# Row maxima on ScalarE's queue, q and k spread in 24 larger DMAs, weights through a ring, another order of work

## What was changed

The DMA of the maxima is issued by ScalarE. The spread copies cover a half of the heads each (128 KB in place of 64 KB), 24 in a stage, and the order of the heads inside the pieces follows. The bounces and the scratch are gone: 29 pieces of weights, each 256 KB or less, go through a ring of six staging buffers, and a third of the first and some of the later low halves are made on GpSimd. The small constants load later. The rank of a step is the length of the longest path from it to the end, with a shift for each kind of step; the assumed length of a step that sends maxima goes from 0.5 to 0.8 us, and that of a spread step is 3.9 us for six copies. The scratch for dynamic DMAs is set to 1024.

```diff
+HALVES = 2
+WIDE = KC // HALVES
+PAIRS = NP // HALVES
+STAGED = 6
+def on_vector(n):
+    return n % 3 != 2 if n < 3 * KC else n > 6 * KC
...
-        for n in range(NG):
+        for n in range(HALVES):
             for u in range(2):
-                add("expand", (g, n, u), "SP", 2.7, [("piece_low", g, 1, u), ("st", b, 4 * n + 3)], landing=2.5)
+                add("expand", (g, n, u), "SP", 3.9, [("piece_low", g, 1, u), ("st", b, PAIRS * (n + 1) - 1)], landing=2.5)
...
-            add("peak_rows", (g, n), "SP", 0.5, [("peak_copy", g, n)], landing=2.2)
+            add("peak_rows", (g, n), "ACT", 0.8, [("peak_copy", g, n)], landing=2.2)
...
-            rank[k] = g * period + first + apart * seen.get(g, 0)
...
+        length *= load.get(engine, 1.0)
+        handed = length + landing + (0.2 if engine == "PE" else 0.15)
+        rank[k] = min([-length] + [rank[u] - handed for u in users[k]] +
+                      ([rank[following[k]] - length] if k in following else []))
+    for k in steps:
+        first, apart = shift.get(k[0], (0.0, 0.0))
+        rank[k] += first + apart * (k[1] if len(k) > 2 else 0)
...
+            def w_load(n):
+                if n >= N_QKV_A + STAGED - 2:
+                    sp.wait_ge(*low_done(n - STAGED))
+                sp.dma_start(pieces[n][1], pieces[n][0])\
+                    .then_inc(piece_in[n] if n < N_QKV_A else stage_in[slot_of(n)], 16)
...
                 if g:
-                    sp.wait_ge(S["st_done"], NP * (g - 1) + 4 * (n + 1))
-                heads = slice(GH * n, GH * (n + 1))
+                    sp.wait_ge(S["st_done"], NP * (g - 1) + PAIRS * (n + 1))
+                heads = slice(WIDE * GH * n, WIDE * GH * (n + 1))
                 for r, piece in enumerate((PIECES_Q, PIECES_K)[u]):
-                    sp.dma_start((qt, kt)[u][r:FENCE:SLOTS, heads, :], pieces_t[:, u, piece, n, :])\
+                    sp.dma_start((qt, kt)[u][r:FENCE:SLOTS, heads, :], pieces_t[:, u, piece, WIDE * n:WIDE * (n + 1), :])\
                         .then_inc(S[f"qk_in{n}"], 16)
...
-            def bounce(m):
-                src, via, _ = matrices[m]
-                sp.dma_start(via, src).then_inc(bounce_done[m], 16)
...
-                if p % 4 == 0:
-                    pe.wait_ge(S[f"qk_in{p // 4}"], qk_landed(g))
+                if p % PAIRS == 0:
+                    pe.wait_ge(S[f"qk_in{p // PAIRS}"], qk_landed(g))
...
+            def peak_rows(g, n):
+                act.wait_ge(S["peak_copied"], NG * g + n + 1)
+                r0 = P // 2 * (n % 2)
+                act.dma_start(qt[PEAK:ROWS, GH * n:GH * (n + 1), :], nmt[r0:r0 + 3 * 2 * GH, :])\
+                    .then_inc(S[f"prow_in{n}"], 16)
...
+            def w_low_pool(n):
+                pool.wait_ge(S["wsplit_h"], n + 1)
+                nc.gpsimd.tensor_tensor(pieces[n][3], pieces[n][1], pieces[n][2], ALU.subtract)\
+                    .then_inc(S["wsplit_p"], 1)
```

More of the change, by code:

```diff
@@ new lines @@
+SWITCH = 0.09
+PRODUCTS = ("qkv", "wo", "ffn", "h")
+LOAD = dict(PE=1.5, DVE=1.5)
+SHIFT = dict(at=(-291.6, 0), at_high=(-74.4, 0), at_low=(-75.7, -0.53), b_rows=(32.2, 1.84), exp=(-133.1, 0.98),
+             expand=(111.8, -0.57), ffn=(33.8, -3.28), ffn_out=(-34.6, 0.14), h=(17.5, 1.64),
+             h_out=(-290.8, -1.17), hwt=(2.6, -1.43), hwt_high=(-104.4, 0), hwt_low=(284.3, -0.54),
+             ln1_norm=(67, -0.85), ln1_power=(130.5, 0), ln1_stats=(410.8, 0), ln2_norm=(-142.8, -0.51),
+             ln2_power=(-98.3, 0.11), ln2_stats=(-16.7, -0.25), mask=(-143.6, -0.3), o_copy=(36.9, -1.22),
+             o_norm=(-56, -0.11), o_turn=(-117.9, 0.07), peak_copy=(475.2, 0), peak_min=(-65.3, 0),
+             peak_pieces=(-3.7, 1.59), peak_rows=(16.5, 0), peak_turn=(-165.9, 0), piece_high=(-214.7, 0),
+             piece_low=(-75.2, 0.21), piece_mid=(130.4, 0.21), piece_rest=(-256.6, -1.79), pv=(16.9, -1.31),
+             qk_norm=(-29.2, 4.2), qk_power=(-97.2, 0.49), qkv=(12.1, 0.5), qkv_out=(-40.5, -1.97),
+             route_exp=(-204.8, 0), route_max=(57.3, 0.97), route_rank=(-195.2, -0.23),
+             route_weight=(-439.5, 1.02), s=(6, -1.14), s_max=(-276.6, -1.94), small_constants=(-216.3, -0.84),
+             st=(7.2, -0.29), turn=(-0.7, -2.28), v_copy=(51.6, 1.16), w_high=(-363.2, 0.78), w_load=(145.8, 0.09),
+             w_low=(83.7, -0.99), w_low_pool=(193.9, -0.99), wo=(-2.8, -1.36), wo_out=(-67.2, -0.06),
+             x2_bias=(-151.4, 0.53), x2_load=(-13.3, 0), x2_plus=(-57, -1.11), x2t=(2.9, -1.28),
+             x2t_high=(1.9, 1.56), x2t_low=(-118.5, -0.4), x_load=(-37.4, -0.49), xt=(-5.6, 0.03),
+             xt_high=(20.3, 0), xt_low=(-131.1, -0.95), y_store=(-118.1, 1.49))
@@ L78, in add, with lows @@
         steps[(kind, *at)] = (engine, length, after, take, give, landing)
+    def lows(n):
+        return ("w_low" if on_vector(n) else "w_low_pool", n)
     N_A, N_OUT, N_BASE, N_GATE, N_LOW = (KC * 3, KC * 4, KC * 5, KC * 6, KC * 6 + 1)
@@ L82, in work @@
     for n in range(3 * KC):
[L83 to L89, removed]
-    for n in range(N_B + KC):
[L91 to L94, removed]
+        add("piece_in", (n,), "queue", 6.3 if n == 0 else 1.6 if n in (KC, 2 * KC) else 0.8,
+            [("piece_in", n - 1)] if n else [])
+    for n in range(3 * KC, N_B + KC):
+        add("w_load", (n,), "SP", 0.46, ([("x_load", 1)] if n == 3 * KC else []) +
+            ([lows(n - STAGED)] if n >= 3 * KC + STAGED - 2 else []), landing=4.0)
+    for n in range(N_B + KC):
+        after = [("piece_in", n) if n < N_A else ("w_load", n)]
+        if N_LOW <= n < N_B:
+            after.append(("qkv", NB - 1, 1, (n - N_LOW) // KC, KC - 1))
+        if n >= N_B:
+            after.append(("wo", NB - 1, 1, KC - 1))
+        add("w_high", (n,), "ACT", 0.62, after)
+        add("w_low" if on_vector(n) else "w_low_pool", (n,), "DVE" if on_vector(n) else "POOL",
+            0.69 if on_vector(n) else 1.27, [("w_high", n)])
+    add("constants_in", (0,), "queue", 2.3, [("piece_in", 3 * KC - 1)])
     add("small_constants", (0,), "DVE", 0.5, [("constants_in", 0)])
@@ L114, in work @@
                 if t == 0 and g % NB == 0:
-                    first.append(("w_low", KC * (n + 1) - 1 + (0 if a else N_LOW)))
+                    first += [lows(c) for c in range(KC * n, KC * (n + 1))] if a else [lows(N_LOW + KC * (n + 1) - 1)]
                 if g == NB:
@@ L121, in work @@
                 add("qkv_out", (g, t, n), "DVE", 2.5 if n < 2 and a else 0.69,
-                    [("qkv", g, t, n, KC - 1), ("small_constants", 0)],
+                    [("qkv", g, t, n, KC - 1)],
                     give="products")
@@ L128, in work @@
             for u in range(2):
-                add("turn", (g, t, u), "PE", 0.46, [("qk_norm" if a else "qkv_out", g, t, u)], take="turns")
+                add("turn", (g, t, u), "PE", 0.46, [("qk_norm" if a else "qkv_out", g, t, u)] +
+                    [("expand", b, n, r) for n in range(HALVES) for r in range(2)], take="turns")
                 add("piece_high", (g, t, u), "ACT", 0.6,
-                    [("turn", g, t, u)] + [("expand", b, n, r) for n in range(NG) for r in range(2)])
+                    [("turn", g, t, u)] + [("expand", b, n, r) for n in range(HALVES) for r in range(2)])
                 add("piece_rest", (g, t, u), "DVE", 0.69, [("piece_high", g, t, u)], give="turns")
@@ L201, in work, with order_of_work @@
     return steps
-def order_of_work(turn_of=TURN_OF, period=PERIOD):
+def order_of_work(shift=SHIFT, load=LOAD):
     steps = work()
@@ L220, in order_of_work @@
         kinds.setdefault(steps[ks[0]][0], []).append(kind)
[L221 to L226, removed]
-            rank[k] = g * period + first + apart * seen.get(g, 0)
-            seen[g] = seen.get(g, 0) + 1
+    following = {}
+    for ks in queue.values():
+        following.update(zip(ks, ks[1:]))
+    rank, todo = {}, list(steps)
+    while todo:
+        k = todo[-1]
+        later = [u for u in users[k] + ([following[k]] if k in following else []) if u not in rank]
+        if later:
+            todo += later
+            continue
+        todo.pop()
+        if k in rank:
+            continue
+        engine, length, _, _, _, landing = steps[k]
+        length *= load.get(engine, 1.0)
[5 more added lines that the diff above has]
+        rank[k] += first + apart * (k[1] if len(k) > 2 else 0)
     head = {kind: 0 for kind in queue}
     free = {e: 0.0 for e in kinds}
-    banks, turns_free, units, given = 2, True, {}, set()
+    banks, turns_free, units, given, products = 2, True, {}, set(), True
     order, events, now = [], [], 0.0
@@ L260, in order_of_work @@
                         units[k[:-1] if k[0] != "h" else k] = len(units)
+                    if engine == "PE":
+                        if k[0] in PRODUCTS and not products:
+                            length += SWITCH
+                        products = k[0] in PRODUCTS
                     free[engine] = now + length
```

(92 more changed lines are left out.)

32 lines of the change are left out of this document (8 added, 24 removed).

## The computation

```
def attn_a(h):                        # h = layernorm(x)
    q, k, v = split(clip(h @ Wqkv.T, -8, 8))
    q, k = layer_norm(q) * w + b, layer_norm(k) * w + b
    s = q @ k.T / 4 + slope * (pos_k - pos_q)      # per head, causal
    return softmax(s) @ v @ Wout.T
def ffn(h):                           # 8 experts of rank 16, top 2
    route = normalised top-2 of softmax(h @ W_gate.T)
    return h @ W_base.T + b_base + sum_e route_e * (h @ A_e.T) @ B_e.T
x = x + attn_a(layernorm(x));  x = x + ffn(layernorm(x))
x = x + attn_b(layernorm(x));  x = x + ffn(layernorm(x))  # biases; causal in blocks of 64
```

## The kernel as it stood

| | |
|---|---|
| time, median of 3 (lowest to highest) | 634.34 us (632.3 to 637.72) |
| the profiled execution: time, span | 633.33 us, 631.6 us |
| TensorE (PE) busy | 528.7 us, 84% |
| VectorE (DVE) busy | 417.0 us, 66% |
| GpSimd (POOL) busy | 233.2 us, 37% |
| ScalarE (ACT) busy | 213.4 us, 34% |
| mean granted clock of TensorE | 0.93 |
| DMA | 58.89 MB, mean 93 GB/s |

### One profiled run, no edit

One profiled execution on the slowest core, in us unless ns is written; L12 is line 12 of the kernel. 1 busy time (PEld: TensorE's weight loads), 2 busy tenths in 40 slices (PEclk: granted clock), 3 DMA queues, 4 the chain that ended last, 5 costly groups with the idle time before them and its releaser, 6 DMA issues.

```text
span 631.6 us, 11156 instructions
## 1 busy us (share of the span) xinstructions
PE 528.7 (84%) x4000; PEld 387.6 (61%) x4000; DVE 417.0 (66%) x878; ACT 213.4 (34%) x370; POOL 233.2 (37%) x398
## 2 busy tenths in 40 slices
PE   3594589869997998699998999689899999399676
PEld 3472367547775676467765786467667767276365
DVE  6878476877856899357656796468656765276243
ACT  4231034533342444143243443332334342134310
POOL 0341164545422364135421453256324552143320
PEclk9996779989998999799999999989899999699978
DMA  8947625320135145420234022420233013400100
GB/s 289 274 159 226 183 69 143 103 60 2 43 94 168 68 146 153 121 85 2 55 95 135 30 93 75 146 58 11 70 109 85 3 31 97 144 2 9 60 1 33
DMA packets 68469, 58.89 MB, mean 93 GB/s; under 512 B 8968, under 2 KB 58376, under 8 KB 67488
## 3 DMA queue, kind: packets, MB, share of 16 engines
q1 hardware_dynamic: 68416, 58.19, 31.9%
HBM read 28.41 MB, written 11.03 MB: 62 GB/s over the span
## 4 chain that ended last, share of the span: by engine, by line
PE 48%; SPq 27%; DVE 9%; DMA 8%; issue 5%; ACT 2%; POOL 2%; ACTq 0%; DVEq 0%; POOLq 0%
SPq L510 23%; PE ps_mm L565 10%; PE ps_mm L567 9%; PE ps_mm L566 9%; PE ps_tr L572 5%; PE ps_pv L659 4%; PE ps_st L634 3%; DMA qt<-nmt 3%; PE ps_s L610 3%; PE ps_s L615 2%; DMA pt<-wqkv 2%; PE ps_st L636 2%; DMA kt<-pieces_t 1%; PE ps_s L613 1%; DMA mid<-x 1%
## 5 line engine op out<-in xcount | busy, mean ns | idle before, releaser
L983 DVE TENSOR_REDUCE pm<-ps_s 128x6 f32<-128x768 f32 x128 | 122.0, 953 | 70.7 <-PE ps_s L615 69.7
L876 POOL TENSOR_SCALAR_AFFINE_SELECT pt<-pt 128x512 f32<-128x512 f32 x128 | 83.6, 654 | 180.9 <-ACT pt L787 180.8
L787 ACT ACTIVATE pt<-ps_st 128x768 f32<-128x768 f32 x128 | 103.7, 810 | 115.0 <-PE ps_st L636 114.7
L634 PE MATMUL ps_st<-qt,kt 112*128 112x256 bf16 x256 | 60.0, 287 | 41.3 <-DMA qt<-nmt 36.2
L565 PE MATMUL ps_mm<-wq_h,xt_h 128*128 128x512 f32 x192 | 91.4, 476 | 0.3 <-DVE x L1018 0.3
L610 PE MATMUL ps_s<-cbf 128*128 128x256 bf16 x256 | 74.3, 290 | 16.2 <-DVE pm L983 11.1
L566 PE MATMUL ps_mm<-wq_l,xt_h 128*128 128x512 f32 x192 | 79.5, 414 | 0.0
L567 PE MATMUL ps_mm<-wq_h,xt_l 128*128 128x512 f32 x192 | 79.4, 413 | 0.0
L615 PE MATMUL ps_s<-kt,qt 109*128 109x256 bf16 x256 | 73.1, 285 | 0.0
L634 PEld LDWEIGHTS ps_st<-qt,kt 112*128 112x128 bf16 x256 | 25.7, 100 | 69.2 <-issue 59.3
L613 PE MATMUL ps_s<-kt,qt 109*128 109x128 bf16 x256 | 58.7, 229 | 0.0
(11 more groups left out here) (121 smaller groups left out, 1082.7 us busy)
## 6 DMA issues: line engine op xcount, KB each, us to landing
qt<-pieces_t SPq DMA_DIRECT2D x192, 64.0 KB
kt<-pieces_t SPq DMA_DIRECT2D x192, 64.0 KB
wq_l<-scratch SPq DMA_DIRECT2D x3, 1024.0 KB, 4.8
row<-rows SPq DMA_DIRECT2D x9, 256.0 KB, 6.6
xa<-x SPq DMA_DIRECT2D x4, 512.0 KB, 5.0
pt<-wqkv SPq DMA_DIRECT2D x8, 256.0 KB, 5.7
x<-x SPq DMA_DIRECT2D x4, 512.0 KB, 4.7
wo_l<-scratch SPq DMA_DIRECT2D x2, 1024.0 KB, 6.2
```

The lines of the kernel that those rows point to most:

```text
L634: pe.matmul(bank[:, 0:3 * P].rearrange("p (b q) -> p b q", b=3)[:, 0:3:2, :], kt[0:ROWS, h, 0:P], qt[0:ROWS, h, :].rearrange("p (b q) -> p ...
L787: nc.scalar.activation(pt[:, p % PT_RING, :, :], ps_st[:, :].rearrange("p (e f) -> p e f", e=2)[:, :, 0:SEQ + P], ACT.Exp, scale=HD ** -0. ...
L876: nc.gpsimd.affine_select(out=w, in_=w, compare_op=ALU.is_ge, fill=0.0, base=0, pattern=[[0, 4], [1, P]], channel_multiplier=-1).then_inc( ...
L983: nc.vector.tensor_reduce(pm[:, p, :, :], ps_s[:, :].rearrange("p (e f) -> p e f", e=2)[:, :, 0:3 * P] .rearrange("p e (b k) -> p e b k", ...
```

## On the chip

The edit saved 10.8% of the run time.

The changed kernel took 566.5 us (median of 4 runs, 563.11 to 566.7) beside 633.65 us for the kernel before: ratio 0.8918, 95% interval 0.8865 to 0.8971. That is 67 us; the forecast was 22.

What follows compares the result with a forecast made beforehand. It took SyncE's queue, where the maxima stand behind 384 spread issues, as what TensorE pays for most. Terms: -30 - 5 - 3 + 16 = -22 us, from 634.3 to 612 us, range 594 to 630.

Steps and rivals of the forecast that it cites:

- TensorE waits 36.2 us for the maxima because they stand behind the spread issues: SyncE's queue: taking the maxima's DMAs out should remove most of TensorE's 36.2 us in nine waits, say 30 us.
- given back to the next waits: VectorE's maxima and ScalarE's exponentials: transposed scores meet these waits next, and ScalarE takes on 32 issues; 16 us lost.
- Halving the spread issues gives back 5 us: SyncE's spread copies of q and k: fewer issues return perhaps 5 of the 21.7 and 4.7 us waited for them.
- The ring of staging buffers in place of the bounces: Weight loading early in the kernel: a ring without bounces may give 3 us.
- The way to a slower kernel: Spread copies: 128 KB issues take twice as long, first scores wait 7 us more per stage; about 660 us, slower chance 0.10.

## Afterwards

### Why the prediction was wrong

**The main cause of the outcome is the order of work, which paid most together with the shorter queue that it was laid out for; the forecast valued only the queue.** The kernel took 566.5 us, 67 us less than before. With the new ranks and the true length of a spread step alone, and every DMA and queue as before, it took 595.4 us: 38 us. With the shorter queue alone (maxima on ScalarE, 24 DMAs in a stage that spread q and k in place of 48, the plan told of both) under the old ranks it took 598.7 us: 35 us. Each is about half, and together they give 67 of the 73 that the two would add up to.

**What lies under both is a length in the plan.** The plan of the kernel before took six spread issues to last 2.7 us. Its trace has them 0.64 us apart (start us, us, what):

```profile
245.02 0.60 SPq L510
245.67 0.60 SPq L510
```

That is 3.84 us for six, so with 64 such steps SyncE's queue had 64 x 1.14 = 73 us more work than the plan believed. Correcting that number alone, 2.7 to 3.9, gave 607.6 us, 25 of the 67 us. Both of the runs above contain it. Starting from 607.6 us, the new ranks gave 12 us more (595.4) and the shorter queue 9 us more (598.7), but the two together, with the ring, 41 us (566.5): more than their sum of 21. A contrary run bears the length out: with 48 spread issues in the changed kernel it took 683.0 us while the plan thought a step half as long as it was, and 621.1 us once the plan was told. The plans say the same of themselves, for `order_of_work` also returns the end that it expects. The two that had the length wrong expected 562 us (the kernel before, 633.7 measured) and 557 us (the one of 683.0). With the length right they expected 583 us (607.6 measured), 611 us (621.1) and 557 us (the changed kernel, 566.5).

What stays open is how the right length helps. It moved steps on every engine, and on SyncE's queue the spread steps of the next stage still went ahead of a stage's last maxima about as often as before (24 and 22 of them over seven stages). The new ranks did clear that queue, to 7.

**"TensorE waits 36.2 us for the maxima because they stand behind the spread issues": true as a wait, wrong as a price, 30 us, for moving them.** In the changed kernel the wait did go to 1.1 us. But it also went to 1.2 us with the maxima still on SyncE's queue and 48 issues in it, when only the order was new. In the changed kernel with the maxima put back on SyncE it was 9.0 us, and that cost 6.5 us (573.0). In the kernel before, moving the maxima alone took the wait to 1.8 us and gave 18 us (615.5), half of it, since the exponentials and the maxima's pieces then came last.

The Trainium skill says under "DMA: Bandwidth & Descriptors", section "Issuing engines are not separate DMA queues", that issuing from several engines saves only the issuing sequencer's time, which it calls usually small beside the DMA. For one issue the trace of the kernel before agrees: it held the queue for 598 ns, and the three longest waits for a spread copy to land, in the chain that ended last, are 2.04 to 3.50 us. In sum it was not small here: 384 spread issues held SyncE's queue for 230 us.

**The sum, -30 (the maxima's wait) - 5 (fewer spread issues) - 3 (the ring) + 16 (given back to the next waits) = -22 us, failed by a term that it did not have.** It left the order out, which in the changed kernel is worth 32 us (598.8 us with the old ranks). What it did count can be set beside the run with the shorter queue alone. There TensorE's idle time fell from 102.9 to 596.1 - 517.0 = 79.1 us, 24 us. That this is near the 22 of the sum is luck, for it came by other terms: the wait for the maxima gave 32.6 us (36.2 to 3.6) and the wait for k grew (4.7 to 7.2). Of the 16 us to be given back to VectorE's maxima and the exponentials, 1.2 us showed there (11.1 to 11.7 and 4.8 to 5.4) and some 5 us in other waits. The other 12 us that this run gained were busy time: 528.7 to 517.0 us for the same instructions, at a mean granted clock of 0.966 in place of 0.930. The forecast took TensorE's busy time as fixed. In the full change it was 16.5 us.

**"Halving the spread issues gives back 5 us": too little.** Under the old ranks the kernel went from 615.5 us, with the maxima alone moved, to 598.7 us with 24 issues as well: 17 us, the right length in the plan included. Under the new ranks it went from 595.4 us, with 48 issues and the maxima on SyncE, to 573.0 us with 24, the maxima still on SyncE: 22 us, the ring and the later constants included. So one way down is about 25 us for the length, 12 for the new ranks, 22 for fewer issues and the ring, and 6.5 for the maxima on ScalarE's queue, to which the forecast gave the most. Taken in another order, the steps have other prices.

**"The ring of staging buffers in place of the bounces (weights copied through a scratch in DRAM), 3 us early": not seen.** With the old ranks the kernel took 598.7 us with the bounces and 598.8 us with the ring. Under the new ranks it was not tried alone, but nothing came earlier: VectorE's first row maximum started 54.9 us into the kernel before, 56.8 us with the new ranks alone, and 58.0 us in the changed kernel.

**The way to a slower kernel, issues that take twice as long for 128 KB, did not come about.** An issue of 128 KB held the queue for 600 ns, one of 64 KB for 598 ns. Halving the count halved the time for which they hold the queue.

Open: what halving the issues is worth under the new ranks apart from the ring and the constants. The run with 48 issues that the plan knows of lost 54 us (621.1 to 566.5), but there the first scores also wait for half the heads rather than a quarter. The shifts of the ranks are those of the changed kernel, so the 12 us that the new ranks gave with the old queue need not be the most that such ranks can give there. Likewise the old ranks were not set anew for the shorter queue.

### What to carry to other kernels

Where a program lays out the order of work from assumed durations, hold each of them against the trace first, and count DMA issues as work of the queue that issues them: correcting one length that was 30% too short gave 25 us of 634. A long wait for a DMA behind other issues says that the queue is late, not yet that the DMA must move: an order that knew the queue took the same wait away without moving it. A wait that goes away is not a gain of its length either: 36.2 us of wait went to 1.8 us, and 18 us were gained. When the order changes, put a term for it into the sum. TensorE's busy time need not stay fixed, so give it a term of its own as well.

### What the runs showed of the hardware

The time that a spread issue holds SyncE's queue was the same for both sizes: 598 ns for 64 KB, 600 and 602 ns for 128 KB (medians for q and k), with starts 0.64 us apart in the chain. An issue of the 12 KB of maxima held SyncE's queue for 753 ns in the kernel before and ScalarE's for 729 ns in the changed one.

TensorE's busy time for the same 4000 instructions went from 528.7 us to 512.2 us as its idle time halved: the mean granted clock went from 0.930 to 0.964, and to 1.00 over the 420 us in which it was busy for 97% of the time. The idle time in sum does not settle it: with the new ranks alone it was 66.7 us and the busy time 527.1 us (clock 0.939), with the shorter queue alone 79.1 us and 517.0 us (0.966). In the profiled executions the five kernels with 24 spread issues in a stage show 512.2 to 520.3 us, the six with 48 show 523.5 to 545.4 us; why is open.
